# Attention without loops, with the first mixture's rows and logits made inside it

### Which function is being tuned?

```python
x = x + attn_a(layernorm(x))       # qkv projection, banded linear scores, layer norm with w, b
x = x + ffn(layernorm(x))          # mixture of 8 experts, the best 2 of each token
x = x + attn_b(layernorm(x))
x = x + ffn(layernorm(x))          # the same mixture again

# attn_a
qkv = x @ W_qkv + b_qkv; q, k, v = split(qkv, 3)
scores = (q @ k.T) / sqrt(C * 64) * band_mask      # a token sees itself and the 63 before it
return layer_norm(scores @ v, ln_w, ln_b)
# ffn
logits = x @ Wg + bg
probs = softmax(logits / 5.0); vals, idx = top_k(probs, 2)   # gates from vals
h = gelu(x @ W1[e] + b1[e]); out = h @ W2[e] + b2[e]; y = sum of gates * out
```

### What was edited?

Attention's loops over groups are written out, and each of its G + 3 = 11 steps has a place for the first mixture's work of three groups behind: VectorE takes the statistics of the residual sum, ScalarE normalises it, TensorE transposes it and makes logits, SyncE writes the rows to the table. `mixture_rows` runs for the second mixture alone. The bias of v moves from GpSimd to VectorE, which now empties v's PSUM with it. Loads are reordered. The work of the first mixture that ran beside `mixture_rows` (narrow constants, the first half of w1's low parts) moves into `mixture_slots`.

```diff
 # attention, SyncE
-                sp.dma_start(cst[:, :], consts).then_inc(s_w, 16)
+                load_x(0)
+                sp.dma_start(cst[:, 0:P], consts[:, 0:P]).then_inc(s_id, 16)
                 sp.dma_start(w_sb[:, :, :], w_qkv.rearrange("(c p) n -> p c n", p=P)).then_inc(s_w, 16)
...
-                sp.wait_ge(s_w, 16 * 8)
+                sp.dma_start(cst[:, P:CONST_W], consts[:, P:CONST_W]).then_inc(s_cst, 16)
...
+                for g in range(G + 3):
+                    if 1 <= g <= EXPERTS:
+                        low_out(g - 1)
+                    if g >= 3:
+                        row_out(g - 3)
+                    if 2 <= g < G + 2:
+                        x_out(g - 2)
 # attention, ScalarE
+                def normalise_1(g):
+                    act.wait_ge(s_sh, g + 1)
...
+                    for t in range(GT):
+                        act.activation(rows1[:, g % 2, t, :], x_sb[:, g * GT + t, :], ACT.Identity,
+                                       scale=rs[:, 2 * GT + t:2 * GT + t + 1], bias=shift[:, t:t + 1]).then_inc(s_rows1, 1)
+                def take_turned(g):
+                    act.wait_ge(s_tt, g + 1)
...
+                    for k in range(KC):
+                        act.activation(turned[:, k, :], bank[2 + k][:, :], ACT.Copy).then_inc(s_tx, 1)
...
+                for g in range(G + 3):
+                    if g < G:
+                        take_q_k(g)
+                    if g >= 3:
...
+                        normalise_1(g - 3)
+                    if g < G - 1:
                         copy_rows(g + 1)
+                    if g < EXPERTS:
+                        round_weights(g, 0)
+                    if 1 <= g <= G:
+                        take_out(g - 1, 0)
+                        take_out(g - 1, 1)
+                    if g >= 3:
+                        take_turned(g - 3)
...
+                    if g < EXPERTS:
+                        round_weights(g, 1)
 # attention, VectorE
+                def measure_residual(g):
+                    for t in range(GT):
+                        dve.wait_ge(s_res, GT * g + t + 1)
+                        steps.did(dve.bn_stats(st[:, 2 * GT + t, :], x_sb[:, g * GT + t, :]))
...
+                def take_v(g):
...
+                    for h in range(2):
+                        dve.wait_ge(s_v, 2 * g + h + 1)
+                        dve.tensor_tensor(v_sb[:, g % 3, 2 * h:2 * h + 2, :], bank[4 + h][:, :].rearrange("p (t n) -> p t n", t=2),
+                                          bv_sb[:, :].unsqueeze(1).to_broadcast([P, 2, D]), ALU.add).then_inc(s_vs, 1)
+                def keep_logits(g):
+                    dve.wait_ge(s_lg, g + 1)
+                    dve.tensor_tensor(logit[:, g * GT:(g + 1) * GT, :],
+                                      bank[6][:, D:D + GT * EXPERTS].rearrange("p (t e) -> p t e", t=GT),
+                                      bg_sb[:, :].unsqueeze(1).to_broadcast([P, GT, EXPERTS]), ALU.add).then_inc(s_lgs, 1)
...
+                for g in range(G + 3):
+                    if g + 1 < G:
                         front(g + 1)
+                    if g + 2 < G:
+                        measure_x(g + 2)
+                    if g >= 4:
+                        keep_logits(g - 4)
+                    if 2 <= g < G + 2:
+                        measure_out(g - 2)
...
+                    moments_of(lo, hi)
+                    if g >= 3:
+                        shift_of_residual()
+                    if 2 <= g < G + 1:
+                        out_rows(g - 2)
+                    elif g == G + 1:
+                        last_rows(g - 2)
+                    if g < G:
+                        take_v(g)
+                    if 1 <= g <= G:
+                        masked(g - 1, 0)
+                        masked(g - 1, 1)
+                    if g + 1 < G:
                         left(g + 1)
+                    if 1 <= g <= G:
                         masked(g - 1, 2)
                         masked(g - 1, 3)
+                    if 2 <= g < G + 2:
+                        measure_residual(g - 2)
+                keep_logits(G - 1)
 # attention, GpSimd
-                    pool.tensor_tensor(v_g, v_g, bv_sb[:, :].unsqueeze(1).to_broadcast([P, GT, D]), ALU.add).then_inc(s_vs, 2)
 # attention, TensorE
+                def turn_1(g):
+                    pe.wait_ge(s_rows1, GT * (g + 1))
+                    last = min(g + 4, G - 1)
+                    pe.wait_ge(s_xlo, KC * (last + 1))
+                    pe.wait_ge(s_xhi, KC * (last + 1))
...
+                    transpose_rows(pe, rows1, g % 2, bank[2:4], s_tt)
+                def logits(g):
+                    pe.wait_ge(s_tx, KC * (g + 1))
...
+                    for t in range(GT):
+                        for k in range(KC):
+                            mm = pe.matmul(bank[6][:, D + t * EXPERTS:D + (t + 1) * EXPERTS],
+                                           turned[:, k, t * P:(t + 1) * P], wg_sb[:, k, :], start=(k == 0), stop=(k == KC - 1))
...
+                for g in range(G + 3):
+                    if g < G:
+                        project(g)
+                    if g < G - 1:
+                        turn(g + 1)
+                    if 1 <= g <= G:
...
+                        scores(g - 1, 0)
+                        scores(g - 1, 1)
+                        values(g - 1, 0)
+                        scores(g - 1, 2)
+                        values(g - 1, 1)
+                    if g >= 3:
+                        turn_1(g - 3)
+                    if 1 <= g <= G:
+                        scores(g - 1, 3)
+                        values(g - 1, 2)
+                        values(g - 1, 3)
+                    if g >= 3:
+                        logits(g - 3)
 # mixture
+                if n == 2:
+                    mixture_rows(n, total, w1_lo, s_low, logit)
 # mixture_slots, SyncE and ScalarE
+                if n == 1:
+                    load_low(sp, 0, w1_lo, 0, EXPERTS // 2, s_low[0])
                 load_low(sp, 0, w1_lo, EXPERTS // 2, EXPERTS // 2, s_low[0])
...
+                act.activation(cb[:, 0:P], const("before"), ACT.Copy).then_inc(s_cb, 1)
+                act.activation(places[:, :, :], const("iota").unsqueeze(2).to_broadcast([P, P, PART]), ACT.Copy).then_inc(s_narrow, 1)
```

More of the change, by code:

```diff
@@ L160, in tiled, with moments @@
             dram[g * GN:(g + 1) * GN, :].rearrange("(t p) n -> p t n", p=P)
-    def moments(eng, steps, n, of=None, between=()):
+    def moments(eng, steps, n, of=None, between=(), at=0):
         of = of or st
@@ L170, in pause @@
                 between.pop(0)()
-        v, m, r, a, b, h = (t[:, 0:n] for t in (var, mean, rs, ra, rb, half))
-        mean_even, m2_even, mean_odd, m2_odd = (of[:, 0:n, i] for i in (1, 2, 4, 5))
+        v, m, r, a, b, h = (t[:, at:at + n] for t in (var, mean, rs, ra, rb, half))
+        mean_even, m2_even, mean_odd, m2_odd = (of[:, at:at + n, i] for i in (1, 2, 4, 5))
         steps.did(eng.tensor_tensor(a, mean_even, mean_odd, ALU.add))
@@ L249, in multiply, with attention @@
             mm.then_inc(done, 1)
-    def attention():
+    def attention(logit):
+        G = GROUPS
         with ExitStack() as c:
             x_sb = sb("a_x_sb", [P, TILES, D], c=c)
-            rows = sb("a_rows_sb", [P, 3, GT, D], c=c)
+            rows = sb("a_rows_sb", [P, 2, GT, D], c=c)
+            turned = sb("a_turned", [P, KC, GN], c=c)
+            rows1 = sb("a_rows1_sb", [P, 2, GT, D], c=c)
+            w_sb = rows1[:, :, :, :].rearrange("p a t n -> p (a t n)")[:, 0:KC * 3 * D].rearrange("p (c n) -> p c n", c=KC)
             xn_hi, xn_lo = (sb(f"a_xn_{part}", [P, KC, GN], F32R, c=c) for part in ("hi", "lo"))
@@ L273, in attention @@
             zeros = sb("zeros", [P, ROW], c=c)
-            s_x0, s_x1, s_x2 = (sem(f"a_x{i}") for i in range(3))
-            s_w = sem("a_weights")
+            st = sb("a_st", [P, 3 * GT, 6], c=c)
+            shift = sb("a_shift", [P, GT], c=c)
+            s_x = [sem(f"a_x{g}") for g in range(G)]
+            s_id, s_cst, s_w, s_b = sem("a_identity"), sem("a_constants"), sem("a_weights"), sem("a_small_weights")
             s_stage = [sem(f"a_staged{p}") for p in range(2)]
@@ L287, in attention @@
             s_qk, s_qks = sem("a_qk_psum"), sem("a_qk")
-            s_v, s_va, s_vs = sem("a_v_psum"), sem("a_v_copied"), sem("a_v")
+            s_v, s_vs = sem("a_v_psum"), sem("a_v")
             s_s, s_ss = sem("a_scores_psum"), sem("a_scores")
             s_o, s_os = sem("a_out_psum"), sem("a_out")
-            s_xout = sem("a_x_out")
-            s_st = sem("a_x_statistics")
             s_n = sem("a_out_used")
             s_xb = sem("a_x_and_bias")
+            s_scaled = sem("a_out_scaled")
             s_res = sem("a_residual")
+            s_xout = sem("a_x_out")
+            s_sh = sem("a_shift_ready")
+            s_rows1 = sem("a_rows1")
+            s_rout = [sem(f"a_rows1_out{p}") for p in range(2)]
```

(198 more changed lines are left out.)

129 lines of the change are left out of this document (70 added, 59 removed).

### What does the profiler show before the change?

One profiled execution on the slowest core, in us unless ns is written; L12 is line 12 of the kernel. 1 busy time (PEld: TensorE's weight loads), 2 busy tenths in 40 slices (PEclk: granted clock), 3 DMA queues, 4 the chain that ended last, 5 costly groups with the idle time before them and its releaser, 6 DMA issues. The chain is left out here.

```text
span 1068.6 us, 20770 instructions
## 1 busy us (share of the span) xinstructions
PE 890.7 (83%) x5432; PEld 758.0 (71%) x5432; DVE 637.4 (60%) x1645; ACT 431.6 (40%) x850; POOL 525.6 (49%) x353
## 2 busy tenths in 40 slices
PE   4898985185799999999728997995669999999994
PEld 3787885132599999999627776882237999999994
DVE  5677866538365565555447784684454655655652
ACT  2444431141355555555413332322314555555552
POOL 0657766200477777778511110000005777777873
PEclk9998987695799999999959998897858999999998
DMA  8632352499244444454342000126963444444443
GB/s 287 236 129 99 114 170 89 132 290 350 57 71 75 78 81 75 78 80 78 46 138 79 0 0 1 40 98 215 316 242 69 77 74 81 76 79 81 80 68 40
DMA packets 88939, 119.38 MB, mean 112 GB/s; under 512 B 15312, under 2 KB 75216, under 8 KB 88336
## 3 DMA queue, kind: packets, MB, share of 16 engines
q0 software_dynamic: 27264, 37.82, 21.8%
q1 hardware_dynamic: 59056, 78.58, 21.8%
q10 hardware_dynamic: 2528, 1.85, 0.6%
HBM read 71.00 MB, written 47.22 MB: 111 GB/s over the span
## 5 line engine op out<-in xcount | busy, mean ns | idle before, releaser
L1023 POOL DMA_INDIRECT m_xg<-row_table,m_idx x142 | 160.4, 1129 | 194.9 <-issue 107.7
L1128 DVE TENSOR_TENSOR m_ht_lo<-m_ht,m_ht_hi 128x512 fp32r<-128x512 f32 x142 | 98.3, 692 | 147.2 <-ACT m_ht L1080 147.2
L1079 ACT ACTIVATE m_ht_hi<-bank 128x512 fp32r<-128x512 f32 x142 | 85.0, 599 | 207.5 <-PE bank L1176 207.4
L1030 POOL DMA_INDIRECT sum<-m_y_sc,m_idx x71 | 113.5, 1599 | 42.4 <-SPq L1052 19.0
L1030 POOL DMA_INDIRECT out_x<-m_y_sc,m_idx x71 | 113.5, 1598 | 40.7 <-SPq L1052 21.2
L242 PE MATMUL bank<-w_hi,m_xt_hi 128*128 x284 | 102.7, 443 | 1.1 <-ACT m_xt_hi L1066 1.1
L242 PE MATMUL bank<-w_hi,m_ht_hi 128*128 x568 | 101.9, 301 | 1.5 <-ACT m_ht_hi L1079 1.5
L1114 DVE TENSOR_TENSOR m_h<-bank,m_b 128x512 f32<-128x512 f32 x142 | 97.0, 683 | 5.7 <-PE bank L247 5.5
L1122 DVE TENSOR_TENSOR m_y<-bank,m_b 128x256 f32<-128x256 f32 x142 | 60.2, 424 | 58.8 <-PE bank L247 58.0
L247 PE MATMUL bank<-w_hi,m_ht_lo 128*128 x568 | 90.6, 281 | 0.0
L247 PE MATMUL bank<-w_hi,m_xt_lo 128*128 x284 | 90.2, 399 | 0.0
(11 more groups left out here) (191 smaller groups left out, 1717.2 us busy)
## 6 DMA issues: line engine op xcount, KB each, us to landing
m_w_lo<-w_low SPq DMA_DIRECT2D x8, 2048.0 KB, 10.3
a_stage<-in_w SPq DMA_DIRECT2D x16, 512.0 KB, 5.7
w_low<-a_stage SPq DMA_DIRECT2D x16, 512.0 KB, 2.7
row_table<-m_rows_sb SPq DMA_DIRECT2D x16, 512.0 KB, 3.5
a_x_sb<-in_x SPq DMA_DIRECT2D x8, 512.0 KB, 6.6
sum<-a_x_sb SPq DMA_DIRECT2D x8, 512.0 KB, 4.4
m_x_in<-sum SPq DMA_DIRECT2D x8, 512.0 KB, 4.5
m_b<-in_b SPq DMA_DIRECT2D x2, 2048.0 KB, 9.9
```

Source lines behind the costliest of these rows:

```text
L1023: pool.indirect_dma_start(xg[s % RING][:, :], None, table, bass.IndirectOffsetOnAxis(idx[:, s:s + 1], 0)).then_inc(s_g[s % RING], 16)
L1030: pool.indirect_dma_start(total, bass.IndirectOffsetOnAxis(idx[:, s:s + 1], 0), y_sc[s % RING][:, :], None, compute_op=ALU.add).then_inc(s ...
L1079: act.activation(ht_hi[:, :, :], in_bank, ACT.Gelu).then_inc(f_ghi, 1)
L1128: dve.tensor_tensor(ht_lo[:, :, :], ht[:, :, :], ht_hi[:, :, :].bitcast(F32), ALU.subtract).then_inc(f_glo, 1)
```

### How long did it take before?

| | before |
|---|---|
| median of 3 runs | 1076.87 us |
| the profiled execution | 1070.43 us, span 1068.6 us |
| busy PE / DVE / ACT / POOL | 890.7 / 637.4 / 431.6 / 525.6 us |
| DMA | 119.38 MB, mean 112 GB/s |

### Did it help?

Faster: a run takes 2.9% less time than it did.

The changed kernel takes 1042.53 us (median of 4 runs, 1038.19 to 1045.27) against 1076.59 us before (4 runs); the ratio is 0.9713, with a 95% interval of 0.9681 to 0.9744. The profiled execution has a span of 1036.4 us instead of 1068.6. The kernel before varied from one set of runs to the next (medians 1076.59, 1070.06 and 1071.18 us), so runs are compared by their ratio to the kernel before on the same chip.

A forecast was written before the change was run, and what follows sets the result against it. The prediction saw a load-paced stage in series before the slots, and steps with TensorE mostly busy but waiting for VectorE's rows. It summed 38.8 - 5 - 6 + 3 - 1, about 30 us gained: 1047 us, range 1037 to 1059.

The forecast's parts named there:

- The stage removed: Between attention and the first mixture's slots: the separate rows-and-logits stage, 38.8 us in series and paced by loads, goes.
- Its price in the steps: Attention's five full steps: the mixture's transposes and logits make each about 1 us longer, some 21.5 us; 5 us lost.
- the new order: VectorE in attention's steps: normalising the next group first removes most of TensorE's idle 3.5 us ahead of the transposes.
- the way to the other side: VectorE bounds eight steps at 25 us through v and moments, slots wait 5 us: about 1085 us; slower given 0.04.
- Two steps at the end: End of attention: two short added steps for the last groups replace the drain between 185 and 199; net 6 us lost.
- The start: Kernel start: weights no longer wait for all the constants, where VectorE idled 3.57 us; 3 us back.
- The weights' load in the slot stage: Slot stage: 2 MB of low weights load while DMA is full; up to 5 us lost, 1 counted.

### Why the time fell, and where the prediction was right and wrong

The main cause has two halves of about the same size. One is the separate stage, no longer in series: with it put back into the changed kernel the slots start 16.4 us later (224.05 instead of 207.63), and the kernel's ratio to before goes from 0.971 to 0.988. The other is v's bias, taken from GpSimd and joined to the pass by which VectorE, instead of ScalarE, empties v's PSUM: that move alone, in the kernel before with its loops written out, brought the slots' start from 236.1 to 224.3 us and the time to a ratio of 0.983 (0.978 to 0.988). Put back last in GpSimd's step of the changed kernel, the bias costs 15.7 us of that start. Written-out loops alone gave nothing in time (ratio 1.0013, 0.9994 to 1.0032).

The forecast was 1047 us, by a sum of -29.8 us; 1042.5 was measured. Up to the first gather of the mixture, the two traces differ by 29.4 us, so the sum came out, but by luck: the steps came out 9.9 us better than their term, the end 8.6 us worse and the start 1.5 us worse. The terms, as changes of the time:

- **The stage removed, -38.8 us.** Right: it is gone, and was 38.7 us where it was put back.
- **Its price in the steps, +5 us for five.** The forecast had a step about 1 us longer: the mixture's passes, less TensorE's wait, which they fill. Wrong, in size and sign: the five steps went from 97.9 to 95.6 us, and all seven between the first and the last group's masks shrank by 4.9 us. The one step of 20.3 us that it started from stood for all; the mean of five was 19.6. The added passes were priced at 1.97 us for transposes and 2.5 us for logits; at the full clock they took 1.04 and 1.85 us. And they went into idle time: in the changed kernel without them TensorE idled for 7.7 us in five steps, with them for 2.7, and they lengthened the five by 2.3 us. Where there is less idle time to fill, the price shows: the five steps took 84.9 us in the kernel before with only v's bias moved, and 92.1 us in the changed kernel with the old order of the rows.
- **Why TensorE no longer waits for rows.** Wrong: the forecast gave it to the new order, rows ahead of moments. With the old order put back, TensorE idled for 0.7 us in five steps, the five steps were 3.5 us shorter, and the time was not longer (ratio 0.968, against 0.971). The row that the forecast read, an idle 3.5 us ahead of the transposes, was right; what made the rows late it did not ask. VectorE's small operations were stretched, each until an operation of GpSimd ended, mostly one that makes the weights' remainders: 2.44 us for one that takes 0.15, 19.1 us in five steps. Ahead of those idle 3.5 us three such operations had lost 5.3 us.
- **The v bias.** It has no term in the sum; it stood only in the way to the other side, as a load on VectorE that might make it the bound. In fact VectorE took the bias in the pass that empties PSUM, and GpSimd lost 2.36 us a step; VectorE was busy for 68.0 of 95.6 us in the five steps, less than before. Moved alone, with loops written out, it cut TensorE's wait for rows in five steps from 11.3 us (9.9 with the loops alone) to 2.4, and with the idle time gone the granted clock went from 0.93 to 1.00: 97.9 to 84.9 us. The stretched operations fell from 19.1 us (19.9 with the loops alone) to 12.0. That they alone account for the shorter wait was not shown: GpSimd's queue also became shorter, and ScalarE lost its copy of v. Nor does this move alone bring the 4.3 us of the changed kernel, which has 13.8 us of them without the mixture's work in its steps; why that work lowers them was not tested.
- **Two steps at the end, +6 us net.** Too small: from the last group's mask to the slots, 61.89 us became 37.75, which is the stage's 38.8 less 14.6. The forecast had two short steps for the last groups' rows and logits in place of the old drain. The last two groups go through their rows and logits in a chain with nothing beside it, and at a lower clock (0.59 over the whole stretch, 0.50 in the last such chain, the 1.2 GHz level). The timeline of the last one after the change:

```profile
194.81 0.19 DVE L543 TENSOR_TENSOR logit<-bank,bg_sb 128x32 f32<-128x32 f32 x1 [4.42 <-PE bank L711]
...
198.17 2.07 ACT L408 ACTIVATE a_rows_sb<-a_x_sb,a_shift,rs 128x256 f32<-128x256 f32 x4 [7.04 <-DVE a_shift L487]
...
200.29 1.97 PE L226 MATMUL bank<-cst,a_rows_sb 128*128 128x128 f32 x8 [5.53 <-ACT a_rows_sb L408]
202.30 1.09 ACT L417 ACTIVATE a_turned<-bank 128x512 f32<-128x512 f32 x2 [2.06 <-PE bank L226]
...
203.44 3.58 PE L711 MATMUL bank<-wg_sb,a_turned 128*128 128x8 f32 x16 [1.18 <-ACT a_turned L417]
207.06 0.19 DVE L543 TENSOR_TENSOR logit<-bank,bg_sb 128x32 f32<-128x32 f32 x1 [8.93 <-PE bank L711]
```

  One such chain is 12.3 us (194.81 to 207.06), in which the passes that take 1.85 us in a full step take 3.58 us.
- **The start, -3 us, since the weights no longer wait for all constants.** Too large: the low parts of the weights began 3 us sooner, 11.18 instead of 14.14, but the first group's mask came only 1.5 us sooner (42.80 instead of 44.34).
- **The weights' load in the slot stage, +1 us.** The 2 MB that now load there did not lengthen the stage, which kept its 33.55 us. The first gather came 1.1 us later behind the indices, but not by the loads as far as seen: with the same loads it came as soon as before (1.3 to 1.4 us behind them) in the changed kernel with the old order of the rows and in the one with v's bias last on GpSimd.

Behind the first gather another 2.8 us were gained in the profiled runs. By the trace, about half of it is a part of the change that the forecast passed over: the narrow constants went from GpSimd to ScalarE in the second mixture too. There, VectorE's 1.77 us for a mean on 32 columns, beside GpSimd's copy, became 0.18 us. The rest was not traced further.

### What carries over to other kernels?

When an engine waits for another's result, ask first whether that other engine is slow by itself: short operations with a long duration, ending together with GpSimd's, say that work on GpSimd is not free even if GpSimd has time to spare (busy for 68.5 of 97.9 us here). Joining such work to a pass over PSUM that is made anyway was worth a ratio of 0.983. A stage in series can go into the idle time of a pipeline at a few microseconds (2.3 for five steps here), but its last groups come out at the end as a chain of their own, so price that chain step by step and at the clock granted there (0.50 here, against 1.00 in a full step). GpSimd's queue, worked through in order, passes a late wait on to all behind it: the same bias cost 1107.9 us or 1056.8 us by its place in GpSimd's queue.

### What did the runs show of the hardware that was not expected?

A blocked operation of VectorE counts as busy in the profile: its busy time fell by 7.4 us in five steps while its work grew. Not all operations are stretched: beside the same GpSimd work, the row statistics kept their 1.40 us for four (in the changed kernel with v's bias added last in GpSimd's step), while four normalisations went from 1.37 to 6.72 us. By the same section of the Trainium skill ("SBUF — State Buffer", "Who interferes with whom"), an operation with one SBUF input outside the two-port modes does not contend, and a `tensor_scalar` can be in a two-port mode; the trace agrees with both, by these two rows: no loss for the one, a wait behind GpSimd for the other. In which mode the normalisations ran it does not show.
